# Perceiver layer: mixer stages, scan units and the attention's product store rearranged

## The diff under test

Five things change.

- Attention stores the products of each batch with one transfer, with all parts added: ScalarE copies them in four pieces of 32 partitions and GpSimd adds twice, where it were two copies and one addition. Queries are prepared three pairs ahead instead of one.
- The 33rd stage is written out: the turned probabilities go to the projection banks, and the scores of the next pair are computed between the turns of this one.
- In the mixer the bias is added by a matmul of one row, layer norm and residual are applied by ScalarE with scale and bias (`move`, `more`), and the first loop has one stage less.
- The scan goes in four units of two tiles, GpSimd 0 and 2, VectorE 1 and 3; parts of units 0 and 1 are written into the first loop.
- In the last loop ScalarE applies the normalisation, and TensorE turns tile g-1 in round g, where it turned tile g-2.

```diff
@@ attention @@
-                pool.tensor_tensor(o[:, p % 2, p // 2, :], av[:, gp % 2, 0, :], av[:, gp % 2, 1, :], ALU.add).then_inc(o_done, 1)
+                pool.tensor_tensor(av[rows, 0, :, :], av[rows, 0, :, :], av[rows, 1, :, :], ALU.add).then_inc(s_added, 1)
+                pool.wait_ge(s_added, gp + 1)
+                pool.tensor_tensor(o[rows, b % 2, p // 2 * SQ:p // 2 * SQ + SQ], av[rows, 0, 0, :], av[rows, 0, 1, :], ALU.add).then_inc(o_done, 1)
...
+            scores(LATE)
+            for gp in range(LATE, ALL_PAIRS):
+                for u in range(SBANKS):
+                    turn_probs(gp, u)
+                    if gp + 1 < ALL_PAIRS:
+                        if u == 0:
+                            pe.wait_ge(qb_done, 8 * gp + 16)
+                        score(gp + 1, u)
+                mix(gp)
...
@@ mixer, GpSimd @@
-            scan(pool, link, 0)
+                if g == 5:
+                    pool.wait_ge(mats_done, NORM_T)
+                    runs(pool, link, 0, 0, [1, 2])
+                if g == 6:
+                    runs(pool, link, 0, 0, [3, 4])
+            runs(pool, link, 0, 0, [5, 6, 7])
+            pool.wait_ge(started, 1)
+            states(pool, link, 0, 0)
+            pool.wait_ge(mats_done, 3 * NORM_T)
+            runs(pool, link, 0, 2, range(1, RUN))
+            states(pool, link, 0, 2)
...
@@ mixer, TensorE, first loop: project, then turn and matrices @@
-                    mm = pe.matmul(op[g % 2][:, :], on[:, g % 2, k, :, :].rearrange("r b x -> r (b x)"), woutT[:, k, :],
-                                   start=(k == 0), stop=(k == G - 1))
+                    pe.matmul(op[g % 2][:, :], on[:, g % 2, k, :, :].rearrange("r b x -> r (b x)"), woutT[:, k, :], start=(k == 0), stop=False)
+                mm = pe.matmul(op[g % 2][:, :], ones[0:1, :], bias[0:1, :], start=False, stop=True)
...
-                if 2 <= g < TT + 2:
-                    k = g - 2
-                    pe.wait_ge(xn_done, k + 1)
-                    turn([xnb[:, k % 2, c * P:(c + 1) * P] for c in range(DC)])
-                if g >= 3:
-                    matrices(g - 3)
+                if 1 <= g <= TT:
+                    pe.wait_ge(xn_done, g)
+                    turn([xnb[:, (g - 1) % 2, c * P:(c + 1) * P] for c in range(DC)])
+                if g >= 2:
+                    matrices(g - 2)
@@ mixer, TensorE, last loop @@
-            for g in range(TT + 3):
+            for g in range(TT + 2):
                 if g < TT:
                     project_states(g)
-                if 2 <= g < TT + 2:
-                    k = g - 2
-                    pe.wait_ge(tok_done, k + 1)
-                    turn([t_all[:, k, c * P:(c + 1) * P] for c in range(DC)])
-                if g >= 3:
-                    logits(g - 3)
+                if 1 <= g <= TT:
+                    pe.wait_ge(tok_done, g)
+                    turn([t_all[:, g - 1, c * P:(c + 1) * P] for c in range(DC)])
+                if g >= 2:
+                    logits(g - 2)
@@ mixer, ScalarE, last loop @@
-            for k in range(TT):
-                if k >= 2:
-                    act.wait_ge(lg_done, k - 1)
-                empty(tT[:, k % 2, :, :])
+            for g in range(TT + 1):
+                if g < TT:
+                    act.wait_ge(move2_done, g + 1)
+                    act.activation(t_all[:, g, :], x2[:, g, :], ACT.Identity, bias=move[:, g, 1:2], scale=move[:, g, 0:1]).then_inc(tok_done, 1)
+                if g >= 1:
+                    if g >= 3:
+                        act.wait_ge(lg_done, g - 2)
+                    empty(tT[:, (g - 1) % 2, :, :])
@@ mixer, VectorE: end of the first loop, scan, last loop @@
-            over_norms(TT // NORM_T - 1)
-            scan(dve, link, 1)
+                if g == TT:
+                    dve.wait_ge(mats_done, 2 * NORM_T)
+                    runs(dve, link, 1, 1, range(1, 4))
+                if g == TT + 1:
+                    dve.wait_ge(started, 1)
+                    runs(dve, link, 1, 1, range(4, RUN))
+                    states(dve, link, 1, 1)
+            dve.wait_ge(mats_done, 4 * NORM_T)
+            runs(dve, link, 1, 3, range(1, RUN))
+            states(dve, link, 1, 3)
             for g in range(TT + 1):
                 if g < TT:
                     add_states(g)
                 if g:
-                    normalise(g - 1)
+                    k = g - 1
+                    dve.wait_ge(rstd2_done, k + 1)
+                    dve.tensor_scalar(move[:, k, 1:2], mv[:, k, 0:1], move[:, k, 0:1], -1.0, ALU.mult, ALU.mult).then_inc(move2_done, 1)
```

More of the change, by code:

```diff
@@ L38 @@
 ALL_PAIRS = B * PAIRS
+QRING = 4
+LATE = ALL_PAIRS - PERIODS
 TURNS = [[0, 2, 2, 2], [3, 2, 2, 0]]
@@ L329, in store @@
                 sp.wait_ge(o_done, b * PAIRS + PAIRS)
[L330 to L334, removed]
+                sp.dma_start(o_dram[b, :, :], o[:, b % 2, :]).then_inc(o_out[b % 2], 16)
                 sp.wait_ge(inv_done, b + 1)
@@ L387, in _ @@
             load_q(1)
-            queries(0)
+            for gp in range(QRING - 1):
+                queries(gp)
             for gp in range(ALL_PAIRS):
-                if gp + 1 < ALL_PAIRS:
-                    queries(gp + 1)
+                if gp:
+                    pool.wait_ge(o_done, gp)
+                if gp + QRING - 1 < ALL_PAIRS:
+                    queries(gp + QRING - 1)
                 if gp % PERIODS == 0 and gp and gp // PERIODS + 1 < 2 * B:
@@ L394, in _ @@
                 p = gp % PAIRS
-                pool.wait_ge(qb_done, 8 * min(gp + 2, ALL_PAIRS))
+                pool.wait_ge(qb_done, 8 * min(gp + QRING, ALL_PAIRS))
                 pool.wait_ge(av_read, gp + 1)
-                if p == 0 and gp:
-                    pool.wait_ge(o_out, 96 * (gp // PAIRS))
-                pool.tensor_tensor(o[:, p % 2, p // 2, :], av[:, gp % 2, 0, :], av[:, gp % 2, 1, :], ALU.add).then_inc(o_done, 1)
-            pool.wait_ge(o_out, 96 * B)
+                b = gp // PAIRS
+                if p == 0 and b >= 2:
+                    pool.wait_ge(o_out[b % 2], 16 * (b // 2))
+                rows = slice(64 * (p % 2), 64 * (p % 2) + 64)
+                pool.tensor_tensor(av[rows, 0, :, :], av[rows, 0, :, :], av[rows, 1, :, :], ALU.add).then_inc(s_added, 1)
+                pool.wait_ge(s_added, gp + 1)
+                pool.tensor_tensor(o[rows, b % 2, p // 2 * SQ:p // 2 * SQ + SQ], av[rows, 0, 0, :], av[rows, 0, 1, :], ALU.add).then_inc(o_done, 1)
+            for x in range(2):
+                pool.wait_ge(o_out[x], 16 * (B // 2))
+            pool.wait_ge(inv_out, 32 * B)
             pool.wait_ge(qb_done, 8 * ALL_PAIRS)
@@ L445, in values, with score @@
                 mm.then_inc(filled, 1)
+            def score(gp, j):
+                n = width(j)
+                k = k2[:, KEY_SLOTS[gp // PERIODS, gp % PERIODS, j], 0:n]
+                pe.matmul(s_ps[:, j, 0:n], qb_hi[:, gp % QRING, :], k, start=True, stop=False)
+                pe.matmul(s_ps[:, j, 0:n], qb_lo[:, gp % QRING, :], k, start=False, stop=True).then_inc(s_done, 1)
             def scores(gp):
@@ L455, in scores @@
                         pe.wait_ge(e_lo_done, (gp - 1) * SBANKS + j + 1)
[L456 to L459, removed]
+                    score(gp, j)
             def turn_probs(gp, u):
                 pe.wait_ge(exp_done, gp * SBANKS + u + 1)
+                if gp >= LATE:
+                    n = (gp - LATE) * SBANKS + u
+                    if n < BANKS:
+                        pe.wait_ge(low_done, len(USES))
+                    else:
+                        pe.wait_ge(e_lo_done, LATE * SBANKS + n - BANKS + 1)
                 for k, i in enumerate(CHUNKS[u]):
                     n = TOKENS[i]
-                    mm = pe.transpose(s_ps[0:n, u, k * P:(k + 1) * P], e[:, i * P:i * P + n], ident[:, :])
+                    mm = pe.transpose(probs_bank(gp, u)[0:n, k * P:(k + 1) * P], e[:, i * P:i * P + n], ident[:, :])
                 mm.then_inc(et_done, 1)
@@ L487, in _ @@
                 turn(n)
-            for s in range(STEPS):
+            for s in range(2 * B):
                 for i in range(PERIODS):
@@ L493, in _ @@
                             turn(turns[k])
-                        elif what == "keys" and s < 2 * B:
+                        elif what == "keys":
                             keys(s, i, k)
-                        elif what == "values" and s < 2 * B:
+                        elif what == "values":
                             values(s, i, k)
@@ L578, in products @@
                     act.wait_ge(o_done, gp - 1)
[L579 to L582, removed]
+                for h in range(2):
+                    for part in range(2):
+                        rows = slice(64 * h + 32 * part, 64 * h + 32 * part + 32)
+                        to = slice(64 * (gp % 2) + 32 * h, 64 * (gp % 2) + 32 * h + 32)
```

(181 more changed lines are left out.)

101 lines of the change are left out of this document (36 added, 65 removed).

## The program it belongs to

```python
x = x + xattn(layernorm(x), ctx_1024)     # kv = ctx @ Wkv.T; softmax(q k^T / sqrt(32)) @ v; @ Wout.T + bout
r = layernorm(x)                          # mixer, on every token, then along the 64 tokens of a batch
xn = r * rsqrt(mean(r*r) + eps)
M = (xn @ W_m.T).reshape(B, T, 128, 2, 2)
M = M / maximum(sqrt(sum(M*M)), 1e-6)
S = prefix_products(M)                    # S[t] = M[t] @ ... @ M[0]
x = x + r + out_scale * ((S @ v_vec).reshape(B, T, 256) @ W_proj.T)
t = layernorm(x)                          # router: argmax of t @ Wr, capacity 160, one expert per token
x = x + experts(t)
```

## Baseline

| what | value |
|---|---|
| time, median of 3 runs | 2398.99 us (2398.8 to 2399.89) |
| the profiled execution's own time | 2399.02 us |
| its span in the profile | 2397.3 us |
| TensorE busy | 2257.1 us (94%) |
| VectorE / ScalarE / GpSimd busy | 1313.0 / 1197.6 / 545.2 us |
| mean granted TensorE clock | 0.974 |

### One profiled run, no edit

How to read it: one execution, slowest core, us unless ns; L and a number is a source line. 1 busy time by engine, 2 the same in 40 slices (tenths; PEclk the granted TensorE clock), 3 DMA queues, 4 the chain that set the end, 5 groups by cost and what they waited for, 6 DMA issues and landing times. The chain is left out here.

```text
span 2397.3 us, 41341 instructions
## 1 busy us (share of the span) xinstructions
PE 2257.1 (94%) x16124; PEld 2178.9 (91%) x16124; DVE 1313.0 (55%) x2655; ACT 1197.6 (50%) x3158; POOL 545.2 (23%) x1417
## 2 busy tenths in 40 slices
PE   7999999999999999999999999999999584599995
PEld 6999999999999999999999999999999353599995
DVE  5566666666666666666666666666665378200002
ACT  2465656566555656565656565665565330111110
POOL 1022222222222222222222222222222256100001
PEclk9999999999999999999999999999999897799998
DMA  5111111111011111111111111110100430477673
GB/s 211 43 41 27 43 30 36 31 35 38 28 38 32 44 28 41 30 43 27 41 30 41 30 36 31 35 38 28 38 19 4 141 124 0 140 251 255 242 260 100
DMA packets 96913, 163.49 MB, mean 68 GB/s; under 512 B 14912, under 2 KB 25664, under 8 KB 96592
## 3 DMA queue, kind: packets, MB, share of 16 engines
q1 hardware_dynamic: 90576, 149.83, 19.7%
q0 software_dynamic: 6144, 11.02, 2.0%
HBM read 145.02 MB, written 15.79 MB: 67 GB/s over the span
## 5 line engine op out<-in xcount | busy, mean ns | idle before, releaser
L423 PE MATMUL proj<-wkv_hi,cT_hi 128*128 128x256 f32 (+1 forms) x1664 | 490.4, 295 | 0.0
L621 DVE TENSOR_TENSOR k<-proj,k 64x384 fp32r<-64x384 f32 (+1 forms) x512 | 293.2, 573 | 347.8 <-ACT k L558 344.3
L425 PE MATMUL proj<-wkv_hi,cT_lo 128*128 128x256 f32 (+1 forms) x1664 | 469.9, 282 | 0.0
L424 PE MATMUL proj<-wkv_lo,cT_hi 128*128 128x256 f32 (+1 forms) x1664 | 469.6, 282 | 0.0
L423 PE MATMUL proj<-cT_hi,wkv_hi 128*128 128x384 f32 (+1 forms) x1024 | 370.2, 361 | 0.7 <-DVE cT_lo L616 0.6
L425 PE MATMUL proj<-cT_hi,wkv_lo 128*128 128x384 f32 (+1 forms) x1024 | 352.9, 345 | 0.0
L424 PE MATMUL proj<-cT_lo,wkv_hi 128*128 128x384 f32 (+1 forms) x1024 | 351.9, 344 | 0.0
L571 ACT ACTIVATE e<-s_ps,neg_max 128x384 f32<-128x384 f32 (+1 forms) x512 | 299.2, 591 | 87.4 <-DVE neg_max L635 78.4
L399 POOL TENSOR_TENSOR o<-av 128x64 f32<-128x64 f32 x128 | 40.9, 319 | 1314.4 <-PE s_ps L459 1268.6
L632 DVE TENSOR_REDUCE mx<-s_ps 128x1 f32<-128x384 f32 (+1 forms) x512 | 258.1, 566 | 108.8 <-PE s_ps L459 107.2
L423 PEld LDWEIGHTS proj<-wkv_hi,cT_hi 128*128 128x128 f32 (+1 forms) x1664 | 311.1, 187 | 0.7 <-DVE cT_lo L616 0.6
(11 more groups left out here) (176 smaller groups left out, 3456.5 us busy)
## 6 DMA issues: line engine op xcount, KB each, us to landing
w<-in_L_ffn_W_dram SPq DMA_DIRECT2D x64, 1024.0 KB, 7.7
ring<-in_ctx_dram SPq DMA_DIRECT2D x192, 256.0 KB
q<-q_dram POOLq DMA_DIRECT2D x128, 32.0 KB, 3.1
o_dram<-o SPq DMA_DIRECT2D x64, 64.0 KB, 1.7
ob<-o_dram SPq DMA_DIRECT2D x16, 256.0 KB, 3.7
disp<-zeros SPq DMA_DIRECT2D x1, 2560.0 KB, 16.3
xin<-disp SPq DMA_DIRECT2D x8, 320.0 KB, 7.3
eout<-y POOLq DMA_DIRECT2D x8, 320.0 KB, 3.1
```

The source lines that it names most:

```text
L423: pe.matmul(out, w_hi, m_hi, start=first, stop=False)
L424: pe.matmul(out, w_hi, m_lo, start=False, stop=False)
L425: return pe.matmul(out, w_lo, m_hi, start=False, stop=last)
L621: ins = dve.tensor_tensor(keys_to(s, i, k, sub, 1), keys_out(s, i, k, sub), keys_to(s, i, k, sub, 0).bitcast(F32), ALU.subtract)
```

## On the chip

The edit cost 1.7% of the run time.

The changed kernel takes 2437.74 us (median of 4, 2435.72 to 2440.87) against 2398.89 us, a ratio of 1.0166 with a 95% interval of 1.0154 to 1.0178: slower by 38.9 us, and outside the range given. The profiled execution took 2436.13 us, its span is 2434.4 us.

A forecast was written before the change was run, and what follows sets the result against it. TensorE was taken to bound attention and the experts, a chain over several engines the end of attention and the mixer. Sum: 2399 - 2 - 5 + 18 = 2410 us, between 2394 and 2424.

The forecast's parts named there:

- the length of a round: Last loop of the mixer: a round was to rise from 3.05 us to 6.4 us, 3.3 more.
- the chain: Last loop: projection, addition, normalisation and logits run in sequence; some five and a half rounds pay, about 18 us lost.
- the lower clock: Last loop: if idle gaps lower TensorE's clock, the result is worse than forecast; no size given.
- the loop would begin about 7 us sooner: Start of the mixer's last loop: 7 us sooner, from gains of 2 us and 5 us before it.
- 2 from attention's end and the single store: End of attention: interleaving the last four pairs of heads and storing once gain about 2 us.
- 5 from the scan in units: Mixer, before the last loop: VectorE's scan with half the tokens left gains 5 us, an estimate.
- the mixer's first loop: Early additions go, but the bias matmul lengthens TensorE's share of a round; counted as nothing.
- The last unit's scan: Mixer: VectorE's scan and what follows, up to the first added state, falls from 25.7 to about 13 us.
- GpSimd and VectorE disturbing each other: Mixer's scan, rival: less disturbance, last loop over 25 us sooner, ending near 2390 us; faster by over 0.2%: chance 0.19.
- attention's first 32 stages: Attention: the change's effects on ScalarE and GpSimd there cost and bring nothing, as TensorE fills nearly every slice.

## Looking back

### Why the prediction named the cause and missed the size

The forecast was 2410 us, between 2394 and 2424; 2437.74 us were measured, 38.9 us slower than before where 11 were forecast.

The main cause, foreseen: in the last loop of the mixer TensorE now turns tile g-1 in round g instead of tile g-2. It executes in order, so its next projection waits for that turn, the turn for ScalarE's normalised tile, that for a small VectorE operation which is written behind the addition of tile g, and the addition for TensorE's projection of tile g. Before, these ran side by side and a round took 3.05 us. Now they run one after the other, 8.40 us a round, and the loop grew from 27.98 to 60.75 us. Two runs show that this order makes the loop long: the old order of TensorE put back alone brings the changed kernel to 2406.87 us and its loop to 29.8 us, and the new order alone makes the kernel before 29.2 us slower. Which engine normalises matters little: with VectorE doing it the round was 8.13 us.

The step that failed most is the length of a round. The forecast added the links of the chain up to 6.4 us ("So a round becomes a chain [...] That is 6.4 us"), and took each link's length from rounds in which TensorE hardly waited and ran at or near full clock. The chain makes TensorE wait 2.88 us in each round, the granted clock falls to 0.72 on average, and the projection takes 3.4 to 3.8 us instead of 1.96, the logits up to 1.72 instead of 0.96. These matmuls are links of the chain, so the round is longer by their growth. With that wait filled by matmuls whose product nobody reads, the clock was 1.00, the round 6.25 us, the loop 47.10 us and the kernel 2423.13 us. So the chain at full clock made the loop 19.1 us longer, where 18 were forecast, and the lower clock made it longer by another 13.7 us (60.75 - 47.10), where nothing was counted; in the kernel's time it is 14.6 us (2437.74 - 2423.13). That 6.4 us came so near to 6.25 is in part luck: the sum left out the turn of the tile (0.66 us) and took ScalarE's normalisation at 0.60 us, which took 0.81, but it counted the emptying of a turned tile (0.60), which runs beside the turn.

The forecast named the lower clock in a sentence ("it is worse") and gave it no price, though the trace of the kernel before had one: in its last loop the third tile's projection, behind a wait of 3.19 us, took 3.78 us.

```profile
2026.16 3.78 PE L923 MATMUL op<-wpT,hs 128*128 128x512 f32 x4 [3.19 <-DVE x L1080]
```

The Trainium skill, "TensorE: Matmul & The Clock Gate", section "What's actually happening", says that the array's clock has two states, 1.2 and 2.4 GHz, and that the lower one is the default which activity lifts. The same page of the Trainium skill, section "HAM oscillation — how this bites in real kernels", says of a loop which waits for a DMA in each pass that the array is throttled again in each pass. The trace agrees, with 0.72 in the rounds that wait and 1.00 in the filled ones, though the wait here is for VectorE and ScalarE.

The second step that failed: the loop would begin about 7 us sooner, 2 from attention's end and the single store, 5 from the scan in units. It began 4.2 us later. By the first tile's residual the changed kernel was 3.4 us ahead, but by the eighth it was 0.6 us behind: the mixer's first loop, counted at nothing because the bias matmul was set against the additions that fall away, lost 4.0 us. The traces point to that matmul, which takes 1.12 us of TensorE in a round:

```profile
1923.19 1.12 PE L952 MATMUL op<-bias,ones 1*128 1x512 f32 x2
```

The round that follows took 8.65 us with TensorE busy throughout, where such a round took 7.53 us before (TensorE busy 7.35), and four of the seven rounds grew by 1.05 to 1.16 us. No run took that matmul out. From the eighth residual to the last loop it took 57.78 us against 54.22 before, so 3.6 us more where 5 less were forecast. The last unit's scan took 13.4 us, as forecast (13). But unit 1, which VectorE scans first, took 21 us and not the same 13, because GpSimd scans unit 2 at that time: VectorE's two products of a step took 1.18 us instead of 0.69, the sum 0.66 instead of 0.39. With GpSimd's scan of unit 2 left out (its states zeros), these fell back to 0.69 and 0.39 us, unit 1 took 15.1 us, and the way from the eighth residual to the last loop 50.34 us, which is 3.9 us less than before; the kernel took 2432.20 us. The forecast gave unit 1's scan no length of its own, and where it spoke of GpSimd and VectorE disturbing each other, it took the change to lessen that.

The Trainium skill, "SBUF — State Buffer", section "SBUF: two separate sides", says that VectorE operations with two SBUF inputs and GpSimd operations that read SBUF share a pair of ports, which one holds for a whole instruction while the other waits. The trace agrees that they hold each other up: GpSimd's products took 1.29 us, and VectorE's were stretched from 0.69 to 1.18. But side by side both engines finished a step every 1.91 us, while the two steps by themselves take 1.08 and about 1.6 us, 2.7 together; so the measured steps did not simply follow one another.

What held: attention's first 32 stages took no time, though ScalarE was busier there by 67 us and GpSimd by 63 us (1780 us of it, TensorE busy 1779.10 us in both).

The terms, forecast and measured: up to the eighth residual 2 us less were forecast and 0.6 more were measured; from there to the last loop 5 less and 3.6 more; in the last loop 18 more and 32.8 more, of which 13.7 are the clock. That is 11 forecast, and 37.0 measured of the 37.1 us by which the span grew.

What stays open: with the old order put back the kernel is still about 7 us slower than before (interval 0.20% to 0.45%). In its trace, whose span is 9.4 us longer than before, the mixer begins 2.0 us later, the way from there to the eighth residual is 2.6 us longer, the way on to the last loop 3.6 and the loop 1.8. GpSimd's disturbance of VectorE is large enough for the 3.6 us, but its removal was only tried with the new order, and no run separates the rest.

### What to carry to other kernels

In a loop on engines that execute in order, a stage of lag between producer and consumer is what lets them work side by side; before taking one out, follow each wait of one round back until it closes on itself, and if the circle holds the engine's own next piece, the round is the sum of the circle. Price a TensorE link at the clock it will have with the new waits, not at the clock of the busy rounds it is read from. When VectorE and GpSimd are given work in parallel, price each operation by rows in which the other one is busy.

### What the runs showed of the hardware

- With the new order alone in the kernel before, TensorE waited 2.37 us in each round of about 8 us, and the granted clock was 0.62 on average over five rounds, between its levels of 1.2 and 2.4 GHz. In the changed kernel, matmuls whose product nobody reads, put into the wait of 2.88 us, brought the clock from 0.72 to 1.00 and made the kernel 14.6 us faster.
- Beside each other, VectorE lost far more than GpSimd: a step of the scan went from 1.08 to 1.84 us on VectorE (products and sum), while GpSimd's went from about 1.6 us in the first loop to 1.75 us.
